# Window attention and its network: the output layer one slot later, the network's input normalised to fp8 on ScalarE, the position bias multiplied on GpSimd

**Profiler page.** How to read it: one execution, slowest core, us unless ns; L and a number is a source line. 1 busy time by engine, 2 the same in 40 slices (tenths; PEclk the granted TensorE clock), 3 DMA queues, 4 the chain that set the end, 5 groups by cost and what they waited for, 6 DMA issues and landing times.

```text
span 1304.2 us, 54825 instructions; the slowest of 8 cores (1298.9 to 1304.2 us)
## 1 busy us (share of the span) xinstructions
PE 1212.1 (93%) x20550; PEld 785.5 (60%) x20550; DVE 1004.5 (77%) x3152; ACT 787.3 (60%) x1487; POOL 289.2 (22%) x586
## 2 busy tenths in 40 slices
PE   1999999999999999999999999999999999999764
PEld 0556666666666666666666666666666666666442
DVE  6378887887888878888788888888788788887551
ACT  1346666666666566667656666766666666666433
POOL 3111222122212212221222122122212221221102
PEclk9999999999999999999999999999999999999755
DMA  5122222222222222222222222222222222222100
GB/s 145 46 63 60 53 66 69 63 57 67 70 51 67 68 69 51 65 71 62 55 67 71 49 65 72 67 51 66 69 64 56 67 69 57 62 56 57 35 19 19
DMA packets 127143, 80.05 MB, mean 61 GB/s; under 512 B 87265, under 2 KB 110017, under 8 KB 126785
## 3 DMA queue, kind: packets, MB, share of 16 engines
q1 hardware_dynamic: 125746, 75.63, 22.7%
q10 hardware_dynamic: 1136, 0.92, 0.3%
HBM read 27.25 MB, written 12.58 MB: 31 GB/s over the span
## 4 chain that ended last, share of the span: by engine, by line
PE 86%; ACT 5%; issue 4%; DVE 3%; ACTq 1%; SPq 1%; DMA 0%; DVEq 0%; POOLq 0%
PE conv_ps L1013 16%; PE conv_ps L1014 15%; PE wide_ps L1117 8%; PE conv_ps L1016 6%; PE conv_ps L1037 5%; PE wide_ps L1059 5%; PE wide_ps L1083 5%; PE conv_ps L1144 4%; PE conv_ps L1050 4%; PE wide_ps L1136 4%; PE wide_ps L1070 4%; ACT att_sb L434 3%; PE wide_ps L1162 3%; PE turn_ps L1097 2%; PE turn_ps L1044 2%
## 5 line engine op out<-in xcount | busy, mean ns | idle before, releaser
L1013 PE MATMUL conv_ps<-xa,conv_a 128*128 128x448 f16 (+2 forms) x1152 | 400.0, 347 | 5.1 <-DVE xb L876 4.3
L1014 PE MATMUL conv_ps<-xb,conv_b 128*128 128x448 f16 (+2 forms) x1152 | 398.3, 346 | 0.0
L954 POOL TENSOR_SCALAR xn<-xp,ln_r,ln_nb 128x96 f32<-128x96 f32 x256 | 107.6, 435 | 914.4 <-DVE ln_nb L611 914.4
L402 ACT ACTIVATE p_sp<-wide_ps 128x512 f32<-128x512 f32 x192 | 100.8, 597 | 210.5 <-PE wide_ps L1059 210.5
L1013 PEld LDWEIGHTS conv_ps<-xa,conv_a 128*128 128x128 f16 x1152 | 112.2, 97 | 111.1 <-issue 23.2
L1014 PEld LDWEIGHTS conv_ps<-xb,conv_b 128*128 128x128 f16 x1152 | 113.0, 98 | 100.9 <-issue 21.6
L954 POOL TENSOR_SCALAR xn<-x_pix,ln_r,ln_nb 128x96 f32<-128x96 f32 x256 | 106.2, 426 | 82.2 <-DVE ln_nb L611 82.2
L797 DVE TENSOR_REDUCE z_sp<-p_sp 128x24 f32<-128x1536 f32 x64 | 111.5, 1742 | 0.0
L1117 PE MATMUL wide_ps<-u_sb,aT_ch 96*96 96x64 f32 x1024 | 102.5, 255 | 3.8 <-ACT p_sp L402 2.1
L1117 PEld LDWEIGHTS wide_ps<-u_sb,aT_ch 96*96 96x96 f32 x1024 | 95.4, 170 | 17.5 <-issue 17.5
L445 ACT ACTIVATE h<-wide_ps 128x1536 f16<-128x1536 f32 x64 | 92.8, 1451 | 19.4 <-PE wide_ps L1136 19.4
(11 more groups left out here) (115 smaller groups left out, 2311.6 us busy)
## 6 DMA issues: line engine op xcount, KB each, us to landing
xp<-x_pix SPq DMA_DIRECT2D x64, 192.0 KB, 4.6
kx<-kn SPq DMA_DIRECT2D x384, 32.0 KB, 2.0
xc<-x_chan SPq DMA_DIRECT2D x64, 192.0 KB, 2.9
out<-o_sb SPq DMA_DIRECT2D x64, 192.0 KB, 2.9
v_sb<-qv_sb SPq DMA_DIRECT2D x64, 64.0 KB
v_sb<-v_sb SPq DMA_DIRECT2D x256, 16.0 KB
v_sb<-kv_sb SPq DMA_DIRECT2D x64, 64.0 KB
xr<-xa SPq DMA_DIRECT2D x128, 28.0 KB, 1.9
```

What stands on the lines that cost most here:

```text
L402: nc.scalar.activation(p_sp[:, s % 2, r, :, :, :].rearrange("p w a n -> p (w a n)"), wide_ps[:, r, :], ACT.Exp).then_inc(done["p_sp"], 1)
L954: nc.gpsimd.tensor_scalar(xn[i - 1][:, j, :], src(j), ln_r[:, i - 1, j:j + 1], ln_nb[:, i - 1, j:j + 1], ALU.mult, ALU.add).then_inc(done[ ...
L1013: mm(dst, conv_a[:, dy + 1, cols(dx)], shifted(xa), start=(k == 0), stop=False)
L1014: mm(dst, conv_b[:, dy + 1, cols(dx)], shifted(xb), start=False, stop=False)
```

**Starting point.**

| what | value |
| --- | --- |
| times, three runs | 1307.86, 1395.99, 1476.04 us |
| profiled execution, its own time | 1305.8 us |
| span of the profiled core | 1304.2 us |
| PE busy | 1212.1 us, 93% |
| DVE busy | 1004.5 us, 77% |
| ACT busy | 787.3 us, 60% |
| POOL busy | 289.2 us, 22% |
| share of the chain that ended last | PE 86%, ACT 5%, issue 4%, DVE 3% |

**Computes.**

```python
x = x + conv_attention(ln_c(x))          # (1, 96, 512, 512)
t = to_tokens(x)
t = t + ffn(ln_t(t))                     # 96 -> 384 -> 96

def conv_attention(x):                   # windows of 8x8 pixels, 6 heads of 16 channels
    qkv = einsum('oi,bihw->bohw', qkv_w, xw) + qkv_b
    qkv = conv3x3_depthwise(qkv, dw_w) + dw_b
    q, k, v = split(qkv); q = q * hd ** -0.5
    q, k = q / max(norm(q), 1e-12), k / max(norm(k), 1e-12)      # over the 64 pixels
    attn_ch = softmax(einsum('bhcn,bhdn->bhcd', q, k) * temperature)
    attn_sp = softmax(einsum('bhcn,bhcm->bhnm', q, k) + bias)    # bias: one 64x64 table a head
    out = einsum('bhcd,bhdn->bhcn', attn_ch, v)
    out = einsum('bhcn,bhnm->bhcm', out, attn_sp)
    return einsum('oi,bihw->bohw', proj_w, out) + proj_b

def qlinear(x, W, b):                    # q_mul: to fp8 (5, 2), q_acc: to fp16
    y = q_acc(einsum('bsk,nk->bsn', q_mul(x), q_mul(W)))
    return q_acc(y + q_mul(b))
ffn = lambda t: qlinear(relu(qlinear(t, W1, b1)), W2, b2)
```

**Modification.** The position bias is no longer added on TensorE: its exponential is made once into a table, and GpSimd multiplies the exponentials of the scores by it before VectorE sums them. The weighing by channels becomes 24 products over blocks of 32 channels in place of eight over 96, and its result goes to a bank of conv_ps in place of one of wide_ps; the turn of its weights is one VectorE instruction in place of three. ScalarE normalises the network's input and writes fp8, and TensorE turns it by an fp8 product with an identity. The output layer of the network runs one slot later, and the calls of all engines are in another order.

```diff
-        rel_both = sb("rel_both", [128, HEADS, NP], FP16)
-        fold16 = sb("fold16", [128, 2, NP], FP16)
+        rel_exp = sb("rel_exp", [128, HEADS, NP])
...
-        aT_ch = sb("aT_ch", [C, 2, NW, C])
+        aT_ch = sb("aT_ch", [C, 2, NW, PC])
...
         def units(t):
-            return t + 5, t + 4, t + 3, t + 2, t + 1, t, t - 1
+            return t + 5, t + 4, t + 3, t + 2, t + 1, t, t - 1, t - 2
 
         def last_units(t):
 
-            return *units(t)[3:], (t - 2 if t > LAST_SLOTS[0] else -1)
+            return units(t)[3:]
...
+            def normalise(g):
+
+                after_set(act, "lnnb", g + LAG)
+                after(act, "x2ps", g - 1)
+                for j in range(NQ):
+                    nc.scalar.activation(xn[1][:, j, :], x1_pix[:, j, :], ACT.Identity, bias=ln_nb[:, 1, j:j + 1],
+                                         scale=ln_r[:, 1, j:j + 1], saturate=False).then_inc(done["xn2"], 1)
...
-                nc.scalar.activation(att_sb[:, :], wide_ps[0:C, 1, :], ACT.Copy).then_inc(done["att_sb"], 1)
+                nc.scalar.activation(att_sb[:, :], conv_ps[2][0:C, :], ACT.Copy).then_inc(done["att_sb"], 1)
...
-                b, a, c, n, s, m, g = units(t)
+                b, a, c, n, s, m, g, f = units(t)
                 if live(n):
                     after(act, "cvb", n)
-                    evacuate(n, 1, kv_sb, "kv", "ksq", "kss")
+                    evacuate(n, 1, kv_sb, "kv")
+                    square(n, 1, "ksq", "kss")
                 if live(c):
                     evacuate_v2(c)
+                if live(g):
+                    normalise(g)
                 if live(n):
                     guess_norms(n)
+                if live(f):
+                    network_sums(f, wide_ps[:, 2, :])
                 if live(m):
                     weighted_v(m)
-                if live(s):
-                    spatial_exps(s)
-                if live(s):
-                    channel_exp(s)
+                if live(g):
+                    eight_bits(g, 2)
                 if live(a):
                     after(act, "xps1", a)
...
-                if live(g):
-                    eight_bits(g, 2)
+                if live(c):
+                    after(act, "cva", c)
+                    evacuate(c, 0, qv_sb, "qv")
+                    square(c, 0, "qsq", "qss")
                 if live(m):
                     attended(m)
+                if live(s):
+                    spatial_exps(s)
+                    channel_exp(s)
                 if live(n):
                     turned_qk(n)
                 if live(g):
                     hidden_sums(g)
-                if live(c):
-                    after(act, "cva", c)
-                    evacuate(c, 0, qv_sb, "qv", "qsq", "qss")
+                if live(m):
+                    attended_pixels(m)
+                if b == 1:
+                    act.wait_ge(s_shift, 3)
+                    nc.scalar.activation(rel_exp[:, :, :], rel_shift[:, :, :], ACT.Exp).then_inc(s_rel16, 1)
                 if live(g):
                     hidden_bits(g)
-                if live(m):
-                    attended_pixels(m)
-                if live(g):
-                    network_sums(g, wide_ps[:, 2, :])
                 if b > 0 and (live(b) or live(m)):
                     guess(b)
             for t in LAST_SLOTS:
...
+            def lower_input(a):
+
+                after(dve, "xh_hi", a)
+                nc.vector.tensor_tensor(xb[0:C, a % 2, :], conv_ps[1][0:C, :], xa[0:C, a % 2, :],
+                                        ALU.subtract).then_inc(done["xh_lo"], 1)
...
-                after(dve, "p_sp", s, PAIRS)
+                after(dve, "pb", s, PAIRS)
...
             def turn_weights(s):
 
                 after(dve, "a_ch", s)
-                for r in range(PAIRS):
-                    ch = slice(r * PC, (r + 1) * PC)
-                    nc.vector.transpose(aT_ch[ch, s % 2, :, ch], a_ch[ch, :, :]).then_inc(done["aT_ch"], 1)
+                nc.vector.transpose(aT_ch[:, s % 2, :, :].rearrange("p w c -> p (w c)"),
+                                    a_ch[:, :, :].rearrange("p w d -> p (w d)")).then_inc(done["aT_ch"], 1)
...
-                b, a, c, n, s, m, g = units(t)
-                if live(n):
-                    sum_squares(n, 0, "qsq", "qss")
-                if a > 0 and (live(a) or live(g)):
-                    for step in range(4):
-                        refine(a, step)
+                b, a, c, n, s, m, g, f = units(t)
                 if live(n):
                     sum_squares(n, 1, "ksq", "kss")
                     clamp_squares(n)
+                if live(m):
+                    channel_weights(m)
+                    turn_weights(m)
                 if live(n):
                     refine_norms(n, 0)
                     refine_norms(n, 1)
+                    refine_norms(n, 2)
+                if live(f):
+                    network_bias(f)
                 if live(m):
                     second_heads(m)
-                if live(n):
-                    refine_norms(n, 2)
                 if live(s):
                     scale_scores(s)
                     channel_max(s)
...
                     shift_scores(s)
                 if live(n):
                     norm_k(n)
+                if live(a):
+                    lower_input(a)
                 if live(b):
                     dve.wait_ge(s_xp[b % XB], 16 * (b // XB + 1))
                     statistics(1, b, lambda j: xp[:, b % XB, j, :])
+                if live(c):
+                    sum_squares(c, 0, "qsq", "qss")
+                if live(m):
+                    add_input(m)
                 if live(s):
                     channel_sums(s)
                     channel_inverse(s)
-                if live(a):
-                    after(dve, "xh_hi", a)
-                    nc.vector.tensor_tensor(xb[0:C, a % 2, :], conv_ps[1][0:C, :], xa[0:C, a % 2, :],
-                                            ALU.subtract).then_inc(done["xh_lo"], 1)
-                if live(s):
-                    channel_weights(s)
-                    spatial_sums(s)
-                if live(m):
-                    add_input(m)
+                setup_between(b, s)
                 if live(g):
                     hidden_bias(g)
-                if live(s):
-                    turn_weights(s)
-                setup_between(b, s)
-                if live(s):
-                    spatial_inverse(s)
                 if live(m):
                     statistics_2(m)
                 if b > 0 and (live(b) or live(m)):
                     variances(b)
                 if live(s):
+                    spatial_sums(s)
+                if b > 0 and (live(b) or live(m)):
+                    for step in range(4):
+                        refine(b, step)
+                if live(s):
+                    spatial_inverse(s)
                     divide_v(s)
-                if live(g):
-                    network_bias(g)
...
-            def normalise(i, u, src):
-                after_set(pool, "lnnb", u if i == 1 else u + LAG)
+            def normalise(u):
+                after_set(pool, "lnnb", u)
                 for j in range(NQ):
-                    nc.gpsimd.tensor_scalar(xn[i - 1][:, j, :], src(j), ln_r[:, i - 1, j:j + 1],
-                                            ln_nb[:, i - 1, j:j + 1], ALU.mult, ALU.add).then_inc(done[f"xn{i}"], 1)
+                    nc.gpsimd.tensor_scalar(xn[0][:, j, :], xp[:, u % XB, j, :], ln_r[:, 0, j:j + 1],
+                                            ln_nb[:, 0, j:j + 1], ALU.mult, ALU.add).then_inc(done["xn1"], 1)
+
+            def position_bias(s):
+
+                if s == 0:
+                    pool.wait_ge(s_rel16, 1)
+                for r in range(PAIRS):
+                    pool.wait_ge(done["p_sp"], s * PAIRS + r + 1)
+                    weights = p_sp[:, s % 2, r, :, :, :].rearrange("p w a n -> p w (a n)")
+                    table = rel_exp[:, 2 * r:2 * r + 2, :].rearrange("p a n -> p (a n)")
+                    nc.gpsimd.tensor_tensor(weights, weights,
+                                            table.unsqueeze(1).to_broadcast([128, NW // 2, 2 * NP]),
+                                            ALU.mult).then_inc(done["pb"], 1)
 
             def add_residual(g):
 
...
                   .then_inc(done["out"], 1)
 
             for t in SLOTS:
-                b, a, c, n, s, m, g = units(t)
+                b, a, c, n, s, m, g, f = units(t)
                 if live(a):
                     after(pool, "xps1", a - 1)
-                    normalise(1, a, lambda j: xp[:, a % XB, j, :])
-                if live(g):
-                    normalise(2, g, lambda j: x1_pix[:, j, :])
+                    normalise(a)
+                if live(f):
+                    add_residual(f)
+                if live(s):
+                    position_bias(s)
+            for t in LAST_SLOTS:
```

(124 more changed lines are left out.)

**Estimate beforehand.** TensorE, busy 77.50 of 80 us, was taken to bound the loop. From 1305 us, minus 110 for work leaving TensorE, plus 25 for a new wait and 5 for the last slots, came 1225 us, range 1190 to 1270.

**Outcome.** Faster: a run takes 7.0% less time than it did.

| | before | after |
| --- | --- | --- |
| device time, undisturbed executions | 1304.12, 1307.86 us | 1213.14 to 1216.85 us, median 1214.56 |
| ratio to before, 95% interval | | 0.9302, 0.9268 to 0.9335 |
| span of the profiled core | 1304.2 us | 1213.1 us |
| PE, DVE busy | 1212.1, 1004.5 us | 1126.8, 920.0 us |
| ACT, POOL busy | 787.3, 289.2 us | 893.1, 423.7 us |

In some executions of the kernel before, the cores of a die ran at a lower clock; they are left out here and in all ratios. The kernel after is 7% faster, by about 91 us.

What follows compares the result with a forecast made beforehand.

Steps and rivals of the forecast that it cites:

- the forecast's mechanism: In the loop, TensorE is the limit, so work that leaves it shortens the slot: 1.7 us a slot, 110 us over 64.
- a condition: Work leaving TensorE shortens the slot only as long as no new wait takes its place; no separate size given.
- The bias: Position bias matmuls on TensorE: their removal was to save 0.74 us a slot.
- The turn of the network's input: One TensorE fp32 turn of 0.55 us becomes four fp8 products of about 0.25, 0.3 less a slot.
- the weighing by channels: On TensorE, 16 instructions over 96 rows become 48 in 32-row blocks: 1.38 to 0.7 us, 0.68 less a slot.
- the new wait of the hidden layer for the exponentials: TensorE's hidden layer now waits for all three exponentials of the scores: about 0.4 us a slot, 25 us in all.
- The 5 us for the last slots: In the last slots, where nothing hides it, GpSimd's product lengthens the chain: about 5 us in all.
- ScalarE gained: ScalarE gains four small activations, about 1 us a slot, and stays well below TensorE.
- The strongest way to the other side: Late GpSimd products and sum delay VectorE into the next slot; TensorE waits over 1.8 us a slot, about 1325 us.

**Why the prediction was right.**

- Direction and size: forecast were 1225 us, in a range of 1190 to 1270; measured were 1214.56 us, a ratio of 0.9302 to the kernel before. The main cause is that TensorE, busy 77.5 of 80 us before, lost 1.46 us of work in each of the 64 slots (bias 0.74, weighing by channels 0.36, turns of the inputs 0.36), and that the new order kept new waits shut: the slot went from 18.85 to 17.42 us, and 64 x 1.43 = 92 us is the gain. That the work on TensorE sets the time was the forecast's mechanism, and it held.
- Both halves were needed, which the forecast said only as a condition. The three pieces of work taken off in the old order gave 1346.0 us, slower than before (ratio 1.0324); the new order without them gave 1288.4 us (0.9886); together they gave 1214.6.
- The bias, forecast at 0.74 us a slot, was 0.743. Put back alone, with GpSimd's products out, it took the kernel to 1253.4 us, a slot longer by 0.63.
- The turn of the network's input, forecast to fall from 0.55 to 0.25 us, takes 0.229. The 0.55 came from one slot; the mean before was 1.03 us for both turns, and with the other turn at 0.445 now the saving is 0.36 us in place of 0.3. The fp32 turn put back alone gave 1225.6 us, 11 us more.
- The term that was mis-sized is the weighing by channels. The forecast took half of the scores' time, as the blocks have half the columns, 0.7 us; it measured 1.03 us, as long as the scores' 48 instructions with twice the columns (1.08). So it gave 0.36 us a slot in place of 0.68, 21 us less than forecast. With the products over 96 channels put back the kernel took 1253.5 us, 39 more. Its slot was 0.56 us longer: 0.44 us are the products, and about 0.17 TensorE's wait for VectorE, which had two more turns to do ahead of the operand; other rows were 0.06 shorter. In 43 of 50 slots the products began 0.46 or 0.47 us after the operand was written, where the kernel after has 1.35.
- The second term that was wrong is the new wait of the hidden layer for the exponentials, forecast at 0.4 us a slot, 25 us. It is there (0.14 us named, and about 0.2 more between the projection and the layer), but a wait of the same length ended: before, the layer waited for the copy of the attended values (0.17 us named, and 0.15 ahead of it). The net cost is near zero. The step that failed here is to add the new wait without taking off the old one. The two misses nearly cancel, -21 and +25 us: that the sum came within 10 us is in part luck.
- The 5 us for the last slots were not there: what the span has beyond 64 periods is 97.5 us before and 98.0 after. ScalarE gained 1.5 us a slot and not about 1, which cost nothing: in 80 us of the middle it was busy 62.5, VectorE 64.8 and TensorE 78.9.
- The strongest way to the other side, a late sum behind GpSimd's products that VectorE hands on, did not come about: VectorE comes to the sum 2 us after the products end, and waits 3.7 us in 64 slots. (The time of 1325 us put to it does not follow from its wait: 64 x 1.8 = 115 us on top of 1225 are 1340, or 1315 if the 0.4 us are part of it.) It is real in the old order, where the sum waited 1.2 us in nearly every slot and the turn of the attended input 0.34 us a slot for it. The largest wait there, of the scores for the weighed v, 0.87 us a slot, was not foreseen: GpSimd's residual add held a short VectorE instruction from 0.17 to 1.21 us. With the add moved behind the products that wait fell to 0.18 us, and the old order with all three pieces of work taken off took 1302.9 us, no faster than before (0.9992, 0.9982 to 1.0003).
- Still open: why the bias gives back 0.12 us less than its rows, and which move of the new order is worth the 15 us that it has alone. Named idle time is 0.18 us a slot lower with the new order alone than in the kernel before; no single move was tried, and the ScalarE normalisation and the other bank came with it.

**What to carry to other kernels.**

When work leaves the engine that limits, ask of every stage whether its producer still ends in time in the shorter slot: the same three savings were worth -42 us in one order, nothing in the same order with one GpSimd add moved, and +74 us in another. Work moved to an idle engine needs something between it and its reader; here two microseconds of other VectorE work stand there. Cost small packed matmuls from rows with the same block shape, and do not scale them by their columns: with half the columns of the scores, these products took 1.03 us against 1.08; and subtract the wait that a step has today before adding the one that it will have.

**What the runs showed of the hardware that was not expected.**

A VectorE instruction whose two inputs both lie in SBUF can be held for the whole of a GpSimd tensor-tensor instruction. In the old order with all three pieces of work taken off TensorE, a 96x16 one took 1214 ns (median) beside the 1.16 us add, and 172 ns with the add moved. It was there already in the kernel before, where the same add met the norm of q, and it is gone after (lines of the trace, duration ns lowest, median, highest; before, then after):

```profile
L642 DVE TENSOR_TENSOR qn<-qv_sb,qk_r x64: 677/971/1137, 49.9 to 1227.4; 96x512 f32<-96x512 f32 x64
L642 DVE TENSOR_TENSOR kn<-kv_sb,qk_r x64: 674/677/683, 50.5 to 1228.4; 96x512 f32<-96x512 f32 x64
```

```profile
L668 DVE TENSOR_TENSOR qn<-qv_sb,qk_r x64: 676/677/690, 50.9 to 1141.2; 96x512 f32<-96x512 f32 x64
```

Instructions with one input in PSUM were not held: the addition of the input takes 0.75 us under the products as without them. The Trainium skill has this in SBUF — State Buffer, section "Who interferes with whom": a VectorE instruction with two SBUF inputs contends with a GpSimd instruction that reads SBUF, and the one that comes second is blocked until the first is done. The trace agrees with the block, 1214 against 172 ns. It does not show which of the two came second: in most slots the start of the held instruction stands 0.03 us ahead of that of the add.

The 48 packed fp32 instructions take nearly the same time with 64 columns (1.03 us a slot, 21 ns each) as with 128 (1.08 us, 23 ns each); the first are blocks of 32x32, the second of 32x64. With blocks of 64x32 they take 0.66 us with 32 columns (the channel scores, 14 ns each) and 0.89 us with 128 (the weighing of v). So neither the count nor the columns alone give the time. The Trainium skill, in TensorE: Matmul & The Clock Gate, section "Back-to-back issue gap", gives for single matmuls about 25 ns as the floor from one to the next up to 64 columns. These packed ones are below that with 64 columns and with 32, and the measurement decides.
